# Splitting the expert activations on ScalarE and GpSimd instead of VectorE, with a new order of statements

## The edit

`hidden_of` becomes `product`, which ends after the multiplication. The high part is made by ScalarE (`high_hidden`) and the low part by GpSimd (`low_hidden`). The dependent statements of several VectorE helpers are separated into functions of their own (`rest_of_maximum`, `other_half`, `top_score`, `less_top`, `statistics2`, `moments2`, `denominators`, `divide` and others), each waiting only for the result that it names, and ScalarE's `front_piece` leaves its second activation to `first_part`. All statements of all five engines are put in a new order inside the step, some at another step; the number of steps and the work of TensorE are the same.

```diff
+            def low_hidden(u):                                    # GpSimd
+                pool.wait_ge(hid_hi_done, u.idx + 1)
+                pool.tensor_tensor(hid_lo[u.buf][:, 0:u.cols], hidden[u.buf][:, 0:u.cols],
+                                  hid_hi[u.buf][:, 0:u.cols].bitcast(F32), ALU.subtract).then_inc(hid_lo_done, 1)
...
+            def high_hidden(u):                                   # ScalarE
+                act.wait_ge(v_done, u.idx + 1)
+                if u.prev:
+                    act.wait_ge(y_full, u.prev.idx + 1)
+                elif u.buf >= 2:
+                    act.wait_ge(front_full[Q1], G)
+                act.activation(hid_hi[u.buf][:, 0:u.cols], hidden[u.buf][:, 0:u.cols], ACT.Copy).then_inc(hid_hi_done, 1)
...
-            def hidden_of(u):                                     # VectorE
+            def product(u):
                 dve.wait_ge(u_done, u.idx + 1)
                 dst = hidden[u.buf][:, 0:u.cols]
                 dve.scalar_tensor_tensor(out=dst, in0=dst, scalar=hid_scale[:], in1=h_of(1, u), ...).then_inc(v_done, 1)
-                high, low = hid_hi[u.buf][:, 0:u.cols], hid_lo[u.buf][:, 0:u.cols]
-                dve.wait_ge(v_done, u.idx + 1)
-                if u.prev:
-                    dve.wait_ge(y_full, u.prev.idx + 1)
-                elif u.buf >= 2:
-                    dve.wait_ge(front_full[Q1], G)
-                dve.tensor_copy(high, dst).then_inc(hid_hi_done, 1)
-                dve.wait_ge(hid_hi_done, u.idx + 1)
-                dve.tensor_tensor(low, dst, high.bitcast(F32), ALU.subtract).then_inc(hid_lo_done, 1)
...
-                att_step(dve.tensor_scalar(nm[0], row_max[:, b, :], -1.0, None, ALU.mult))
-                att_wait()
+                att_step(dve.tensor_scalar(nm[0], row_max[:, b, :], -1.0, None, ALU.mult), "maximum")
+            def rest_of_maximum(n):
+                att_wait("maximum")
                 dve.scalar_tensor_tensor(out=nm[1], in0=row_max[:, b, :], scalar=-1.0, in1=nm[0], ...)
...
             for step in RUN:                                      # GpSimd
+                if (u := unit(step - 1, "S")): low_hidden(u)
+                if (g := group(step, 46)) is not None: scatter(g, (0, 1))
-                if (g := group(step, 46)) is not None: scatter(g, (2, 3))
+                if (g := group(step, 47)) is not None: scatter(g, (2, 3))
+                if (u := unit(step, "R")): low_hidden(u)
-                if (g := group(step, 51)) is not None: scatter(g, (6, 7))
+                if (g := group(step, 52)) is not None: scatter(g, (6, 7))
...
             for step in RUN:                                      # TensorE
-                if (u := unit(step, "S")): up(u)
...
-                if (u := unit(step, "S", DOWN_AT)): down(u)
...
+                if (u := unit(step, "R")): up(u)
...
+                if (u := unit(step, "S")): up(u)
...
+                if (u := unit(step, "R", DOWN_AT)): down(u)
+                if (n := batch(step, 21)) is not None: scores_t(n, 2)
+                if (u := unit(step, "S", DOWN_AT)): down(u)
```

More of the change, by code:

```diff
@@ L631, in _ @@
             for step in RUN:
[L632 to L638, removed]
@@ new lines, in _ @@
+                if (g := group(step, 11, 10)) is not None: store_parts(g, 3)
+                if (g := group(step, 9, 9)) is not None: store_parts(g, 2)
+                if step == -5: write_zeros()
+                if (g := group(step, 11, 8)) is not None: load_stack(g, 0, 0)
+                if (g := group(step, 12, 13)) is not None: load_stack(g, 0, 1)
+                if (g := group(step, 19, 15)) is not None: load_stack(g, 1, 1)
+                if (g := group(step, 5, 4)) is not None: store_parts(g, 0)
@@ new lines, in _ @@
+                if (g := group(step, 8, 4)) is not None: store_parts(g, 1)
+                if (g := group(step, -9)): load_x(g)
+                if (n := GATHER_AT.get(step - 2)) is not None: store_out(n)
+                if step == 21: load_stage(2)
+                if (n := batch(step, 29)) is not None: turn(n)
+                if (u := unit(step + 4, "R")): load_rows(u)
+                if (g := group(step, 43)) is not None: store_base(2 * g + 1)
+                if (g := group(step, 16, 12)) is not None: load_stack(g, 1, 0)
@@ L655, in _ @@
+                if (g := group(step, 48)) is not None: clear_tails(g)
+                if (g := group(step, 20)) is not None: load_x2(2 * g + 1)
+                if step == 0: load_stage(1)
+                if (g := group(step, 14)) is not None: load_x2(2 * g)
+                if step == 38: clear_spare()
+                if (g := group(step, 40)) is not None: store_base(2 * g)
+                if step == 19: load_down()
             for n in range(6):
@@ L789, in _ @@
+                if (g := group(step, 49)) is not None: scatter(g, (4, 5))
+                if (g := group(step, 42)) is not None: break_ties(g)
+                if step == -4: more_constants((0, 1, 2))
+                if (g := group(step, 47)) is not None: scatter(g, (2, 3))
+                if (u := unit(step, "R")): low_hidden(u)
+                if (g := group(step, -5)) is not None: rstd_of_norm1(g)
+                if step == 25: split_down()
                 if (n := GATHER_AT.get(step + 1)) is not None: gather(n)
-                if (g := group(step, 8, 4)) is not None: low_part(g, 2)
@@ L791, in _ @@
-                if step == 16: more_constants((3, 4, 5))
+                if step == 14: split_up(0)
+                if (g := group(step, 7, 2)) is not None: low_part(g, 1)
+                if (g := group(step, 10, 8)) is not None: low_part(g, 3)
         @block.scalar
@@ L941, in _ @@
             for step in RUN:
-                if (g := group(step, 10, 11)) is not None: front_piece(g, K1)
-                if step == 7: middle_part(0, 0)
-                if (n := batch(step, 25)) is not None: high_cat(n)
+                if (g := group(step, 3, 2)) is not None: front_piece(g, Q0)
+                if (g := group(step, 7, 5)) is not None: first_part(g, 1)
+                if (n := batch(step, 21)) is not None: exponentials(n, 0)
                 if (g := group(step, 9)): middle_part(g, 2)
+                if (u := unit(step, "S")): gate(u)
@@ L946, in _ @@
+                if (g := group(step, 10, 7)) is not None: front_piece(g, K1)
+                if (g := group(step, 5)): middle_part(g, 0)
+                if (n := GATHER_AT.get(step)) is not None: load_base(n)
+                if (g := group(step, 11)): middle_part(g, 3)
+                if step == 14: split_up(0)
+                if step == 27: split_up(1)
                 if (n := batch(step, 22)) is not None: exponentials(n, 2)
+                if (n := batch(step, 18)) is not None: turned_maximum(n)
@@ L955, in _ @@
[L955 to L960, removed]
+                if (u := unit(step, "R")): gate(u)
                 if (n := batch(step, 21)) is not None: exponentials(n, 1)
-                if (u := unit(step, "R")): gate(u)
@@ new lines, in _ @@
+                if (g := group(step, 1, 1)) is not None: front_piece(g, XT1)
+                if step == 4: middle_part(0, 0)
+                if (n := batch(step, 18)) is not None: load_maximum(n)
+                if (u := unit(step, "S")): high_hidden(u)
+                if (g := group(step, 7)): middle_part(g, 1)
+                if (g := group(step, 52)) is not None: exponentials_of_scores(g)
+                if step == 12: middle_part(0, 3)
+                if (u := unit(step, "R")): high_hidden(u)
@@ new lines, in _ @@
+                if step == 26: split_down()
+                if (u := unit(step, "R", DOWN_AT)): store_rows(u)
+                if (g := group(step, -1)) is not None: normalise1(g)
+                if step == 35: router_high()
+                if (g := group(step, 6, 3)) is not None: front_piece(g, K0)
+                if (n := batch(step, 23)) is not None: take_output(n)
+                if step == 10: middle_part(0, 2)
+                if (g := group(step, 0, 1)) is not None: front_piece(g, XT0)
@@ L1119, in combine, with add_second @@
                     dst = summed[buf]
-                for k in range(2):
-                    if k:
-                        dve.wait_ge(dve_sum, steps["sum"])
-                    ins = dve.scalar_tensor_tensor(out=dst, in0=y_got[buf][:, k, :], scalar=gates[g][:, k, b:b + 1],
-                                                   in1=dst, op0=ALU.mult, op1=ALU.add)
-                    if k:
-                        ins.then_inc(sum_ready, 1)
-                    else:
-                        sum_step(ins)
+                sum_step(dve.scalar_tensor_tensor(out=dst, in0=y_got[buf][:, 0, :], scalar=gates[g][:, 0, b:b + 1],
+                                                  in1=dst, op0=ALU.mult, op1=ALU.add))
+            def add_second(n):
+                g, b = divmod(n, B)
+                buf, uses = sum_buffer(n)
```

(162 more changed lines are left out.)

272 lines of the change are left out of this document (107 added, 165 removed).

## The program it belongs to

```python
x = x + xattn(layernorm(x), ctx, ctx, Wq, bq, Wk, bk, Wv, bv, Wo, bo)     # 16 heads of 16
h = layernorm(x).reshape(4096, 256)
logits = h @ router_w + router_b                                          # 8 routed experts
gates = softmax of the two largest logits, 0 elsewhere
expert(h, w1, w3, w2) = (silu(h @ w1) * (h @ w3)) @ w2                    # 256 -> 128 -> 256
out = x + sum_e gates[e] * expert_e(h) + expert_s0(h) + expert_s1(h)      # 2 shared experts
```

## Baseline

| what | before |
|---|---|
| time, median of three runs | 596.38 us |
| profiled execution: its time / its span | 595.46 us / 593.7 us |
| granted TensorE clock, mean | 0.884 of full speed |
| busy: TensorE / VectorE / ScalarE / GpSimd | 450.0 / 464.9 / 298.9 / 253.2 us |
| share of the span: TensorE / VectorE / ScalarE / GpSimd | 76 / 78 / 50 / 43% |
| chain that ended last | VectorE 32%, TensorE 24%, SyncE's queue 17%, DMA 10%, issue 9%, ScalarE 4%, GpSimd 3% |
| DMA | 111.52 MB in 181,467 packets, mean 188 GB/s |

### One profiled run, no edit

The page is one execution under the profiler, slowest core; times in us unless marked ns, Lnnn a source line. Parts: engine busy times, 40 slices in busy tenths (PEclk is TensorE's granted clock), DMA queues, the critical chain, the costliest instruction groups (busy, mean ns, idle before and its releaser), DMA issues.

```text
span 593.7 us, 15606 instructions
## 1 busy us (share of the span) xinstructions
PE 450.0 (76%) x5345; PEld 377.2 (64%) x5345; DVE 464.9 (78%) x1291; ACT 298.9 (50%) x581; POOL 253.2 (43%) x274
## 2 busy tenths in 40 slices
PE   6746768898898898887899899888678788387500
PEld 4534546776686686766788778776567687287400
DVE  3656697989999999988888988799869787465622
ACT  3454757766767766644566575455433324022200
POOL 3384245413634634523432234218645725464172
PEclk9955787999999999988899999999879989588655
DMA  6799667599799699797999999994767999799642
GB/s 160 197 217 238 185 140 146 115 185 208 178 217 207 162 224 184 169 199 158 195 226 204 208 178 222 180 179 125 201 149 169 246 192 266 162 219 263 229 126 86
DMA packets 181467, 111.52 MB, mean 188 GB/s; under 512 B 74720, under 2 KB 176864, under 8 KB 180960
## 3 DMA queue, kind: packets, MB, share of 16 engines
q1 hardware_dynamic: 158576, 78.66, 65.9%
q0 software_dynamic: 6144, 16.79, 11.4%
q10 hardware_dynamic: 16672, 15.08, 9.0%
HBM read 55.56 MB, written 42.86 MB: 166 GB/s over the span
## 4 chain that ended last, share of the span: by engine, by line
DVE 32%; PE 24%; SPq 17%; DMA 10%; issue 9%; ACT 4%; POOL 3%; ACTq 0%; POOLq 0%; DVEq 0%
SPq L609 8%; PE h_bank L1553 5%; DVE row_max L1037 4%; SPq L552 3%; DVE neg_max L1049 3%; PE misc L1648 2%; DVE hidden L1091 2%; SPq L539 2%; DVE proj L1065 2%; DVE hid_hi L1098 2%; PE s_bank L1621 2%; PE st_bank L1635 2%; PE front_bank L1431 2%; DMA k_stack<-parts_dram 1%; DVE hidden L1084 1%
## 5 line engine op out<-in xcount | busy, mean ns | idle before, releaser
L1037 DVE TENSOR_REDUCE row_max<-s_bank 128x4 f32<-128x512 f32 x128 | 87.4, 683 | 11.8 <-PE s_bank L1621 11.3
L826 ACT ACTIVATE prob<-st_bank 128x512 f32<-128x512 f32 x128 | 74.9, 591 | 4.0 <-PE st_bank L1635 2.0
L750 POOL DMA_INDIRECT rows_dram<-x,small_int x64 | 64.2, 1003 | 27.2 <-issue 15.9
L1553 PE MATMUL h_bank<-rowsT,w_rt 128*128 128x128 f16 x780 | 60.0, 229 | 18.9 <-DMA rowsT<-rows_dram 10.1
L1621 PE MATMUL s_bank<-k_stack,q_stack 96*128 96x128 bf16 x512 | 53.1, 229 | 22.5 <-DVE row_max L1037 19.8
L838 ACT ACTIVATE hidden<-h_bank,small 128x256 f32<-128x256 f32 (+1 forms) x64 | 30.1, 471 | 75.9 <-PE h_bank L1553 58.1
L1553 PEld LDWEIGHTS h_bank<-rowsT,w_rt 128*128 x780 | 52.2, 103 | 24.3 <-issue 21.2
L730 POOL TENSOR_TENSOR parts<-proj,parts 128x512 bf16<-128x512 f32 x32 | 38.5, 1204 | 62.8 <-ACT parts L925 62.8
L719 POOL TENSOR_TENSOR x<-xn,x 128x256 f16<-128x256 f32 x32 | 21.8, 681 | 79.1 <-ACT xn L939 78.9
L1621 PEld LDWEIGHTS s_bank<-k_stack,q_stack 96*128 96x128 bf16 x512 | 32.6, 101 | 34.1 <-DVE row_max L1037 24.7
L1635 PE MATMUL st_bank<-q_stack,k_stack 98*128 98x128 bf16 x512 | 52.7, 229 | 0.4 <-DMA q_stack<-neg_maxT 0.4
(11 more groups left out here) (262 smaller groups left out, 1320.8 us busy)
## 6 DMA issues: line engine op xcount, KB each, us to landing
parts_dram<-parts SPq DMA_DIRECT2D x96, 128.0 KB
y_dram<-y_out ACTq DMA_DIRECT2D x41, 256.0 KB
q_stack<-parts_dram SPq DMA_DIRECT2D x32, 192.0 KB
k_stack<-parts_dram SPq DMA_DIRECT2D x32, 192.0 KB
x_in<-in_x SPq DMA_DIRECT2D x8, 512.0 KB, 5.6
q_stack<-parts_dram SPq DMA_DIRECT2D x32, 128.0 KB
k_stack<-parts_dram SPq DMA_DIRECT2D x32, 128.0 KB
x<-in_x SPq DMA_DIRECT2D x16, 256.0 KB, 3.8
```

Of the source, the lines that this page charges most:

```text
L750: pool.indirect_dma_start(rows_dram[SET_OF[g]][:], bass.IndirectOffsetOnAxis(ap=index[g % 2][:, k, b:b + 1], axis=0), x16[:, (g * B + b) % ...
L826: act.activation(prob[k][:], st_bank[k][:], ACT.Exp).then_inc(exp_done[k], 1)
L1037: dve.tensor_reduce(row_max[:, n % 2, 4 * q:4 * q + 4], s_bank[:].rearrange("p (h t) -> p h t", h=4), AX.X, ALU.max).then_inc(s_max, 1)
L1553: ins = pe.matmul(out_ap, w, x_part, start=(i == 0 and n == 0), stop=(i == len(terms) - 1 and n == len(xs) - 1))
```

## Measured

New time over old: 0.990, so faster.

The kernel with the change takes 590.22 us against 594.71 us of the kernel before in the same runs (medians of ten): ratio 0.990, 95% interval 0.986 to 0.994. It is faster by 1.0%; the forecast, 580 us from 596.4 us, was 2.7%.

What follows compares the result with a forecast made beforehand. From about 110 us until the last expert unit, VectorE was taken to bind, TensorE close behind. 0.32 x 50.2 = 16 us off 596.4 gave 580 us, between 562 and 603 us in 8 of 10 cases.

Steps and rivals of the forecast that it cites:

- the worth of VectorE's time: Feed-forward units: two VectorE operations removed, 50.2 us over 63 units, counted at VectorE's 0.32 chain share as 16 us gained.
- the price of the new places: ScalarE copies and GpSimd subtracts: 36 and 52 us added over 76 units; both have room, so no cost was entered.
- The other side: TensorE's second product waits 355 ns longer per unit; if all 76 stall its queue, 623 us; slower by over 1%: 0.20.
- TensorE's 54 of 60 busy us: Middle stretches: TensorE already over 54 of 60 us busy, work unchanged, so not all 50 us come back.

## Afterwards

### Why the prediction was half right

**The main cause.** Making the two parts on ScalarE and GpSimd takes back most of what freeing VectorE gives, and most of that is GpSimd's part. In the changed kernel, with the two parts put back on VectorE in the new order, the time was 590.62 us (ratio to the kernel before 0.9956); with the multiplication writing the high part itself and no low part made it was 579.52 us (0.9774), and with the change as it is 590.22 us (0.990). Freeing VectorE is worth about 11 us there, and making the parts elsewhere costs 7.5 us by the ratios, 10.7 us by the medians. With the low part alone left out the time was 580.96 us (0.981): most of the cost is gone with it.

**Near: the worth of VectorE's time.** The forecast priced the 50.2 us of VectorE's two operations at VectorE's share of the chain of waits, 0.32, as 16 us. With the parts simply gone, the kernel before gained 12.6 us and the changed kernel's order 11 us, a little less. It is not 50 us because VectorE went over to waiting: with the new order on both sides, its wait for the tanh rose from 33.9 to 53.3 us and for the scores from 17.3 to 25.4 us when the operations went. That the price came near is partly luck. The 50.2 us are those of 63 units, while the forecast counted 76 on the other two engines; VectorE lost 57.8 us, which at 0.32 would be 18.5 us. And VectorE did not bind all of the way that the forecast gave it: where routed units join the shared ones, from about 250 to 415 us, the kernel needed 160 to 165 us with and without the two operations.

**Wrong: the price of the new places.** The step that failed is that ScalarE and GpSimd "both of which have room", so that their 36 and 52 us were entered as nothing. By their busy shares, 50 and 43%, they had room; the move cost 7.5 us all the same, and GpSimd's part is what cost. With the low part left out ScalarE still waited 54.8 us for the product, against 57.0 us in the changed kernel, and yet the time, 580.96 us, is not distinguishable from the 579.52 us without either part. With the low part made as in the change, but not awaited by TensorE, it was 587.06 us; its ratio of 0.9879 (0.9826 to 0.9932) lies above the 0.9774 (0.9734 to 0.9815) without either part, so the cost is not TensorE's wait. It comes with GpSimd's subtractions, 55.6 us of its busy time (308.0 against 252.4 us), and shows on VectorE, which is 9.8 us longer busy with the same instructions and waits 20.0 instead of 13.2 us for the inverse square roots that come from GpSimd's queue. This term should have been entered at 7 to 11 us; the sum would then have given 587 to 591 us.

**The other side was near.** The forecast named as its slower way that the two steps in turn, 355 ns longer for each unit, stall TensorE and the time goes to 623 us. With the order of before kept and the two new statements at the ends of the lists, the time was 627.6 us. The number is close, the mechanism holds only in part: the mean way from the product to the low part grew by 1.02 us (0.86 to 1.88 us), three times the 355 ns, and TensorE's wait for the low part by 19.5 us (16.3 to 35.8 us), while 34 us were lost; the rest was not traced. In the changed kernel the way is 1.63 us and TensorE's wait 10.3 us. The new order as a whole is what makes the move harmless to TensorE; it is not what makes the kernel fast, since the order alone gave 0.4%.

**TensorE.** The forecast gave TensorE's 54 of 60 busy us as one reason for counting only a third of the relief. A busy engine was no proof: with 149 of TensorE's 5345 matmuls, 11.8 us of its busy time, taken out of the changed kernel the time was 586.96 us (0.9886), not distinguishable from 590.22 us.

**Open.** How GpSimd's cost divides between its own queue, whose later results come late, and VectorE's instructions that take longer beside it: no run has one without the other.

### What to carry to other kernels

Idle share on another engine is not a free place. An operation put into the middle of a dependent chain adds two hand-overs and can hold up what stands behind it in its new queue, and it can slow the engine that it was to relieve. Long waits do not tell which of the new places costs: ScalarE's 54.8 us of standing cost nothing that can be seen, GpSimd's subtractions cost about half of the relief by the ratios, more by the medians. Before such a move, price it by leaving out: delete the work (what is the relief worth at most?), delete one new place at a time, and do the work without its consumer's wait (what does it cost where it now lies?). A share of the chain came near as a first price for relief here, in one case; enter the price of the new places beside it.

### What the runs showed of the hardware

GpSimd's subtraction slows VectorE beside it, in some operations and not in others. VectorE's groups by form in the kernel after (busy us, mean ns, idle before):

```profile
L1068 DVE TENSOR_REDUCE row_max<-s_bank 128x4 f32<-128x512 f32 x128 | 87.4, 683 | 26.0 <-PE s_bank L1714 25.6
...
L1287 DVE SCALAR_TENSOR_TENSOR row_of<-rank,row 128x32 f32<-128x32 f32 x16 | 5.1, 358 | 0.0
...
L1156 DVE SCALAR_TENSOR_TENSOR x<-parts,all_gates,x 128x256 f32<-128x256 f32 x6 | 3.7, 622 | 0.2
```

The same in the kernel after without the low part on GpSimd:

```profile
L1060 DVE TENSOR_REDUCE row_max<-s_bank 128x4 f32<-128x512 f32 x128 | 87.3, 682 | 25.4 <-PE s_bank L1706 24.5
...
L1148 DVE SCALAR_TENSOR_TENSOR x<-parts,all_gates,x 128x256 f32<-128x256 f32 x6 | 2.9, 484 | 0.2
...
L1279 DVE SCALAR_TENSOR_TENSOR row_of<-rank,row 128x32 f32<-128x32 f32 x16 | 2.3, 183 | 0.0
```

The reduction that reads its tile from PSUM keeps its 683 ns; the two shown with two tensors in SBUF go from 183 to 358 ns and from 484 to 622 ns. Single instructions of the kernel after show it, two of VectorE's pairs of `row_of`, with what GpSimd did beside each:

```profile
149.49 0.82 DVE L1287 SCALAR_TENSOR_TENSOR row_of<-rank,row 128x32 f32<-128x32 f32 x2
...
149.44 0.72 POOL L757 TENSOR_TENSOR hid_lo<-hidden,hid_hi 128x256 fp32r<-128x256 f32 x1 [2.20 <-ACT hid_hi L856]
...
394.95 0.96 POOL L775 DMA_INDIRECT y_got<-y_dram,small_int  x1 [0.16 <-issue]
395.01 0.28 DVE L1287 SCALAR_TENSOR_TENSOR row_of<-rank,row 128x32 f32<-128x32 f32 x2
```

The five of the eight pairs that ran beside a subtraction took 0.82 to 0.87 us, the other three 0.28 or 0.29 us, two of these beside a DMA that GpSimd issued. VectorE's busy time is 407.1 us with GpSimd's low part and 397.3 us without (busy lines of the two pages), 9.8 us more for the same instructions. The Trainium skill, page "SBUF — State Buffer", section "SBUF: two separate sides", says that VectorE and GpSimd share one pair of ports, held for a whole instruction, for VectorE operations with two SBUF inputs among others; these rows agree. It goes the other way too: at 438.14 us a subtraction that began during such an instruction of VectorE (438.04 us, 0.48 us) took 0.97 us. How much of the 9.8 us lies on the path was not measured.
